# Transposing edge one-hots one chunk ahead, and a new row order for the expert results

## The diff under test

TensorE's look-up is split: `turn_hots` (wait for the one-hots, transpose) and `look_up` (the products). Chunk 0 is turned ahead of the loops; each chunk then turns the next one, in the first loop between its scatter and the last expert's output, in the second between the counts and the scatter. ScalarE's copies (`turned_hots`) move in the same way. In the tail, `ids` numbers a node by partition (p T + t in place of t 128 + p), the loads of `y` follow, so that a partition reads 16 rows that lie together, and the stores of the result are issued from ScalarE's queue in place of SyncE's.

```diff
@@ ScalarE, Edges
                     act.wait_ge(w_in, 16 * (1 + K + NE * K))
+                    turned_hots(0)
...
                                 hidden(u, 0)
-                                turned_hots(k)
                                 for e in range(1, NE):
                                     hidden(u + e, e)
                                     leave(l, q, u + e - 1, e - 1)
                                     if e == 1:
                                         weights_of(k)
+                                turned_hots(k + 1)
                                 leave(l, q, u + NE - 1, NE - 1)
                         with act.Fori(LEAD, rounds) as r:
                             for g in range(RG):
                                 k = (off + r) * RG + g
-                                turned_hots(k)
                                 weights_of(k)
+                                turned_hots(k + 1)
@@ TensorE, Edges
-                    def look_up(k, g):
+                    def turn_hots(k, g):
                         pe.wait_ge(oh_ok, k + 1)
...
                             ins.then_inc(turned, 1)
+
+                    def look_up(k, g):
                         pe.wait_ge(lk_read, k + 1)
...
+                    turn_hots(0, 0)
                     n = levels_of(pe)
...
                                     if e == 3:
                                         scatter(k, g)
+                                turn_hots(k + 1, (g + 1) % RG)
                                 output(u + NE - 1, NE - 1)
...
                                 look_up(k, g)
                                 late_counts(g, r, k)
+                                turn_hots(k + 1, (g + 1) % RG)
                                 scatter(k, g)
@@ routing
-                step(nc.gpsimd.iota(ids[:], pattern=[[P, T]], base=0, channel_multiplier=1))
+                step(nc.gpsimd.iota(ids[:], pattern=[[1, T]], base=0, channel_multiplier=T))
@@ tail, SyncE
-                yv = y.rearrange("(k t p) d -> k p t d", k=2, p=P)
+                yv = y.rearrange("(k p t) d -> k p t d", k=2, p=P)
...
-                ov = out.rearrange("(t p) d -> p t d", p=P)
-                for q in range(NQ):
-                    sp.wait_ge(added, 2 * q + 2)
-                    sp.dma_start(ov[:, q * QT:(q + 1) * QT, :], X[:, q * QT:(q + 1) * QT, :]).then_inc(x_out, 16)
-                sp.wait_ge(x_out, 16 * NQ)
@@ tail, ScalarE
+                ov = out.rearrange("(t p) d -> p t d", p=P)
+                for q in range(NQ):
+                    act.wait_ge(added, 2 * q + 2)
+                    act.dma_start(ov[:, q * QT:(q + 1) * QT, :], X[:, q * QT:(q + 1) * QT, :]).then_inc(x_out, 16)
+                act.wait_ge(x_out, 16 * NQ)
```

## What the kernel has to compute

```python
# second layer: alpha per edge, summed by destination, then a dense FFN of 4 experts
e = leaky_relu(a_src[src] + a_dst[dst], 0.2)
alpha = softmax of e over the edges of one dst
agg = segment_sum(h[src] * alpha, dst) + b_gat
scores = _layernorm(agg, ln_gamma, ln_beta).reshape(M, HEADS, NUM_EXPERTS).mean(1)
topk_s, topk_i = top_k(scores, 2)
out = sum over experts of gate * (gelu(x @ W1[e] + b1[e]) @ W2[e] + b2[e])
# last layer: for each node the two best of 8 experts
h = silu(flat @ w1.T) * (flat @ w3.T)
out = sum over the 2 chosen of gate * (h @ w2.T)
x = x + out
```

## Baseline

| | |
|---|---|
| median of 3 runs | 3351.46 us (3349.49 to 3353.33) |
| profiled execution | 3352.2 us, span 3350.6 us |
| busy: TensorE, VectorE, ScalarE, GpSimd | 74%, 68%, 41%, 33% of the span |
| GpSimd gathers of the Edges stage | 320, 1067 ns each |
| last sum on X in the trace | starts at 3339.97 us, takes 2.29 us |

### One profiled run, no edit

How to read it: one execution, slowest core, us unless ns; L and a number is a source line. 1 busy time by engine, 2 the same in 40 slices (tenths; PEclk the granted TensorE clock), 3 DMA queues, 4 the chain that set the end, 5 groups by cost and what they waited for, 6 DMA issues and landing times. The chain is left out here.

```text
span 3350.6 us, 54182 instructions
## 1 busy us (share of the span) xinstructions
PE 2471.1 (74%) x16350; PEld 1660.4 (50%) x16350; DVE 2274.1 (68%) x4140; ACT 1371.2 (41%) x2278; POOL 1106.0 (33%) x1035
## 2 busy tenths in 40 slices
PE   0352222599999999999458988651589999859993
PEld 0342112344444444444246766541478888736662
DVE  9999899787888878878755555578744444423333
ACT  6230100387878878778435545201421111112221
POOL 0000110577777700000037777600002222224442
PEclk9999999899999999999659999755589999979997
DMA  5999799464655535544222222405345555434446
GB/s 172 364 352 410 312 390 410 128 219 149 200 184 181 217 147 189 196 174 154 61 40 55 50 54 51 34 1 190 115 149 155 158 157 163 120 114 125 124 125 202
DMA packets 233818, 568.58 MB, mean 170 GB/s; under 512 B 52113, under 2 KB 93944, under 8 KB 225134
## 3 DMA queue, kind: packets, MB, share of 16 engines
q1 hardware_dynamic: 146006, 376.34, 32.9%
q10 hardware_dynamic: 56152, 163.80, 13.2%
q0 software_dynamic: 31552, 27.13, 4.4%
HBM read 443.12 MB, written 125.87 MB: 170 GB/s over the span
## 5 line engine op out<-in xcount | busy, mean ns | idle before, releaser
L1892 PE MATMUL at_out<-at_pt,top_H 128*128 128x512 f32 x2048 | 930.9, 601 | 30.3 <-ACT at_agg L1744 30.3
L1734 ACT ACTIVATE at_rl<-at_qrow,at_less,at_steep 128x512 f32<-128x512 f32 x1024 | 742.8, 804 | 81.6 <-DVE at_pt L1820 56.8
L1820 DVE SCALAR_TENSOR_TENSOR at_pt<-at_rl,at_turned 128x1024 f32<-128x1024 f32 x512 | 626.4, 1223 | 155.2 <-PE at_out L1892 84.8
L1892 PEld LDWEIGHTS at_out<-at_pt,top_H 128*128 128x128 f32 x2048 | 372.7, 190 | 433.6 <-issue 390.5
L2111 PE MATMUL at_out<-at_parts,at_a 128*128 128x258 f16 x4096 | 461.8, 274 | 11.4 <-ACT at_parts L2140 11.4
L2111 PEld LDWEIGHTS at_out<-at_parts,at_a 128*128 128x128 fp8e4 x4096 | 399.8, 98 | 65.4 <-issue 11.5
L907 POOL DMA_INDIRECT rec<-at_part x304 | 396.5, 1304 | 106.0 <-issue 90.3
L1169 POOL DMA_INDIRECT edges_GT<-tab,gat_RC x320 | 341.6, 1067 | 100.2 <-issue 88.9
L2059 POOL DMA_INDIRECT slots<-at_Y,at_dest x128 | 122.9, 960 | 399.1 <-DVEq L2285 363.0
L652 PE MATMUL pack_bp<-top_weights,sort_recs 128*128 128x8 bf16 x1696 | 75.9, 170 | 233.9 <-DMA sort_recs<-in_adj_dram 233.9
L2663 POOL DMA_INDIRECT y<-ex_YS,ex_to x156 | 153.3, 983 | 199.7 <-DVE ex_YS L2644 159.9
(11 more groups left out here) (550 smaller groups left out, 3569.7 us busy)
## 6 DMA issues: line engine op xcount, KB each, us to landing
sort_recs<-in_adj_dram SPq DMA_DIRECT2D x212, 512.0 KB, 8.9
at_adj<-in_adj_dram SPq DMA_DIRECT2D x192, 512.0 KB, 7.5
adjT<-at_turned ACTq DMA_DIRECT2D x64, 1024.0 KB
at_a<-adjT SPq DMA_DIRECT2D x128, 512.0 KB, 3.5
bucket_raw<-in_adj_dram ACTq DMA_DIRECT2D x120, 512.0 KB, 10.2
ex_WB<-wts SPq DMA_DIRECT2D x42, 533.0 KB, 3.6
y<-f_YB ACTq DMA_DIRECT2D x64, 256.0 KB, 2.3
f_YB<-y SPq DMA_DIRECT2D x16, 1024.0 KB, 10.1
```

Of the source, the lines that this page charges most:

```text
L1734: ins = nc.scalar.activation(RL[v % NBUF][:, k, :], qrow[:], ACT.Relu, bias=less[:], scale=steep[:, u:u + 1])
L1820: nc.vector.scalar_tensor_tensor(out=PT[v % NBUF][:], in0=RL[v % NBUF][:], scalar=1.0, in1=AT[v // VP % 2][:, 2 * (v % VP):2 * (v % VP) + ...
L1892: ins = nc.tensor.matmul(OUT[:], H[:, u, :], PT[v % NBUF][:, k, :], start=(u == 0), stop=(u == T - 1))
```

## Forecast, written ahead of the run

It took TensorE's in-order wait for copies, VectorE-TensorE hand-overs and tail loads as bounds, with gathers a near floor. 30 + 10 + 7 = 47 us, less a few, gave 3307 us, range 3291 to 3324 in 8 cases of 10.

## Measured

The edit saved 1.8% of the run time.

The changed kernel takes 3290.09 us (median of 4 runs, 3288.37 to 3291.79) against 3350.97 us for the kernel before, run beside it: 60.9 us less, ratio 0.9818 with a 95% interval of 0.9801 to 0.9835. The profiled execution's span fell from 3350.6 to 3288.8 us.

What follows compares the result with a forecast made beforehand.

Steps and rivals of the forecast that it cites:

- the term for these sixteen chunks: Edges, first sixteen chunks: transposing a chunk ahead hides ScalarE's copies behind the last expert's output; about 30 us.
- their full 1.06 us: Edges, first sixteen chunks: the moved transposes are still paid each chunk, in front of the last expert's output; 1.06 us.
- 1.87 us a chunk: Edges, first sixteen chunks: gain per chunk, 3.61 us now less 0.68 for the look-up and 1.06 for the transposes.
- the 0.68 us allowed: Edges, first sixteen chunks: only the look-up stays between output and next expert, 2 x 0.34 us.
- a near floor of 22.1 us a chunk: Edges: gathers take 22.1 us a chunk over twenty chunks, against 24.7 us now, so 22.8 us still barely fits.
- "a few" us: Whole sum of 47 us: an unspecified few us taken off for the near floor of the gathers.
- Last four chunks: Edges, last four: transposes fall into TensorE's wait for the scatter's operand; 3.71 us becomes about 1.2, 10 us in all.
- Tail: Tail: loads from y in runs of 8 KB instead of 512 B save 7 to 8 us; stores may take some back.
- three waits of the sums for the loads: Tail: 8 KB runs take away about three waits like the last one of 2.46 us; 7 to 8 us.
- The way in which it could end slower: Edges: TensorE stands for moved transposes and copies while the old wait returns; 1 us a chunk, about 3364 us; slower 0.03.

## Afterwards

### Why the prediction was right in kind and too small

The time forecast was 3307 us, 44 us less than before; the kernel gained 60.9 us and came to 3290.09 us, 0.9 us below the stated range of 3291 to 3324 us. The main cause of the gain is that TensorE no longer stands, in its program order, behind ScalarE's copies of the one-hots in the first sixteen chunks of the Edges stage: that part became 40.0 us shorter (3.3 us to the first scatter, 36.8 us from there to the sixteenth). Putting nothing but a wait for these copies back into the changed kernel, in front of the last expert's output, cost 49.3 us; that wait is 2.96 us a chunk, longer than the 2.26 us of the kernel before. No run tests the 3.3 us ahead of the first scatter by themselves.

The step that failed is the term for these sixteen chunks, put at 30 us. It had nothing in it for TensorE's clock, which was worth 11.25 us, and it charged the moved transposes with their full 1.06 us, where they cost 0.26 us.

- **First sixteen chunks: mechanism right, size wrong (30 us forecast, 40.0 measured).** Traces split the 15 chunks from the first to the sixteenth scatter: 369.05 us before; 357.80 us in the kernel before with its wait filled by extra products; 325.36 us in the changed kernel with gathers of half the rows; 332.29 us in the changed kernel itself. So the gain of 36.8 us is 11.25 us of clock and 32.4 us of shorter chunks, less 6.9 us that the gathers took back.
  - Shorter chunks: the forecast charged the full 1.06 us for the moved transposes and so came to 1.87 us a chunk. They cost 0.26 us: from the scatter's start to the output's start 1.09 us became 1.35 us. From the look-up's start to the next expert it is 0.91 us instead of the 0.68 us allowed: the look-up takes 0.55 us, and a wait of 0.37 us for ScalarE's activation, which the forecast did not have, follows it. Together 3.61 - 0.91 - 0.26 = 2.44 us a chunk; in chunks at full clock the traces show 23.5 us before and 21.1 us after. Over the 15 chunks it is 357.80 - 325.36 = 32.4 us. A round is one pass of the loop, four chunks; in its first chunk ScalarE loads a function table, 1.28 us, ahead of its activation, and TensorE waits 2.0 us for it. Two of the three such chunks gained only 0.8 and 0.7 us, as the product behind that wait took 3.09 and 2.91 us; the third, at full clock, gained 2.4 us.
  - The clock: the forecast had no term for it. In the kernel before the granted clock was down behind the wait for the copies in seven of the fifteen chunks after the first (0.57 over 4 us in one of them), and the product there took 3.0 to 3.6 us where 1.96 us is usual. In four of the seven the wait was 1.9 to 2.0 us, as in the eight chunks where the clock stayed up; in three, each the first of a round, it was 3.5 to 3.6 us. The price was 369.05 - 357.80 = 11.25 us. The changed kernel does not get all of it back: long after its first chunk three products still took 3.37, 3.48 and 2.54 us, each behind a wait for ScalarE of 1.06 to 1.99 us.
  - The gathers: the forecast named them as a near floor of 22.1 us a chunk, and took "a few" us off. The floor was reached: 22.15 us a chunk, with GpSimd beginning a chunk's gathers every 22.3 us, with no pause over 0.3 us between two gathers. VectorE waited for gathers 44.2 us in fourteen chunks, most of it without harm. With gathers of half the rows GpSimd began a chunk's gathers every 21.5 us and the 15 chunks were 332.29 - 325.36 = 6.9 us shorter, which is the price of the floor as far as these traces show it. That run also moved fewer bytes, so what the issue on GpSimd and the landing of the rows have in it is not separated.
- **Last four chunks: right in mechanism, 10 us forecast, 12.5 measured.** The three times from scatter to scatter fell by 2.7 us on the mean, near the 2.5 us forecast. The first of the four gained 4.3 us (39.40 to 35.11): before, ScalarE's first copy there stood behind the load of a function table, 1.28 us, in the chain from the transposes to the look-up, and in the changed kernel this load falls under VectorE's building of the one-hots. With TensorE's transposes put back behind VectorE's sum of the counts, the three chunks took 86.4 us again, against 86.1 us before and 77.9 us in the changed kernel. ScalarE's table load in the kernel before and in the changed one:

```profile
2142.28 1.28 ACT L1361 ACT_TABLE_LOAD   x1 [10.24 <-PE edges_tb L1441]
```

```profile
2115.64 1.28 ACT L1366 ACT_TABLE_LOAD   x1 [24.67 <-DVEq L1263]
```

- **Tail: 7 to 8 us forecast, 8.4 measured, in part by luck.** The forecast took away three waits of the sums for the loads. They fell from 2.64, 2.60 and 2.46 us to 0.36, 0.44 and 0.94 us, which is 6.0 us and not all of them. The other 2.4 us came from a place that it had no term for: the first sum starts 7.75 us behind the first load's issue in place of 10.17 us. The data rate rose from 282 to 346 GB/s with 8 KB runs. With the stores put back on SyncE's queue the time stayed at 3290.58 us, so with the new row order the queue is not part of the gain.
- **The way in which it could end slower** (TensorE standing in front of the last output for transposes and copies, priced at 1 us a chunk) did not come: in the changed kernel TensorE does not wait for the copies there. With a wait for them put in at that place the kernel took 3339.42 us, 49.3 us more than the changed kernel and still less than the 3350.41 us of the kernel before beside it.

### What to carry to other kernels

When an engine with a fixed program order waits for a hand-over and back (transpose, copy, use), put one piece of other work between the two halves and issue the first half one step ahead; price the moved work by the idle time at its new place, not by its length. Price the removed wait by what TensorE does behind it too: read the durations of the next products, chunk by chunk, for those that take nearly twice as long. And look for the next limit in the same stage (here the gathers at 22 us a chunk), as it sets how much of the gain is kept.

### What was not expected of the hardware

- In the kernel before, waits of 1.34 to 1.39 and 0.57 us stood ahead of a lower granted clock in four chunks and of a full one in eight, and six extra products a chunk, whose result nothing uses, made that kernel 9.4 us faster.
- An indirect gather of 64 rows kept GpSimd 1043 ns, one of 128 rows 1083 ns: on GpSimd the cost went with the instruction, hardly with the rows.
- Six of the eight loads of 1 MB in 512 B runs kept SyncE 3.0 to 3.3 us each at their issue (the first two 0.80 and 1.65 us); in 8 KB runs it took 0.3 to 0.5 us. In the timeline, a load of the kernel before and one of the changed kernel:

```profile
3323.62 3.14 SPq L2537 DMA_DIRECT2D top_H<-y  x1
```

```profile
3254.60 0.48 SPq L2543 DMA_DIRECT2D top_H<-y  x1
```
